# Fine halves of the adjacency by an accumulating transfer, epsilon on its diagonal blocks, one addition of b2

### What is the reference?

```python
# layer 0: GCN on nodes 0..24 in five groups, two convolutions each, fused by a softmax
# layer 1 (the MLP)
agg = epsilon * h + adj @ h
m = agg @ W1 + b1                                  # 512 wide
m = silu(m * rsqrt(mean(m * m) + 1e-6) * rms_weight)
x = x + m @ W2 + b2
# layer 2
xn = layernorm(h) * gamma + beta
A = s_out[:, None] * adj * s_in[None, :]           # from column and row sums of adj
x = x + softplus(xn @ W_self + (xn - A @ xn) @ W_neigh)
# layer 3
x = x + relu((d[:, None] * adj * d[None, :]) @ (h @ W.T + b))
```

### What was edited?

It has four parts, and moves a few instructions to make room for them.

- The fine halves of tiles 1, 3, 2, 5 and 6 are no longer subtracted by VectorE. ScalarE writes the negative of the rounded tile into `adjL` (`negative_hi`), and a transfer of 512 KB from `raw` to `adjL`, issued by GpSimd, adds the tile to it (`lo_transfer`). VectorE keeps tiles 4, 7 and 0.
- Layer 1's aggregation is split for tiles 4 and 7 alone, where it was split for 3, 4 and 5. Its split matmuls start on the coarse half without waiting for the fine one.
- Epsilon no longer has matmuls of its own, except for block 1: VectorE adds `epsI` to the diagonal block of each of the other tiles, into `looped` (`with_epsilon`), and PE takes these 128 columns from `looped` and the rest from where it took them before (`beside`, `looped_part`). A half that has a diagonal block falls into up to three matmuls with the same number of columns.
- b2 is added to all 1,024 columns of x at once, at the MLP's head.

```diff
-SPLIT = [3, 4, 5]
+SPLIT = [4, 7]
-LOWS = [3, 4, 5, 0, 1, 2, 6, 7]
+LOWS = [4, 7, 0]
+LOADED = [1, 3, 2, 5, 6]
...
+            def looped_part(j, g, stop):
+                pe.wait_ge(looped_done, LOOPED.index(j) + 1)
+                return mm(blk(acc1[g], j % HB), blk(h1, j), looped[:, j, :], start=False, stop=stop)
...
-            def a1_split(j, gs=(0, 1)):
+            def a1_split(j):
+                pe.wait_ge(hi_ready, HIGHS.index(j) + 1)
+                pe.wait_ge(h1_hi, SPLIT.index(j) + 1)
+                pe.wait_ge(h1_lo, SPLIT.index(j) + 1)
+                for g in (0, 1):
+                    for c in beside(j, g):
+                        mm(acc1[g][:, c], blk(h1H, j), half(adjH[:, j, :], g)[:, c], start=False, stop=False)
+                        mm(acc1[g][:, c], blk(h1L, j), half(adjH[:, j, :], g)[:, c], start=False, stop=False)
+                looped_part(j, j // HB, False)
                 pe.wait_ge(lo_ready, LOWS.index(j) + 1)
...
+                    if j in LOADED:
+                        pe.wait_ge(lo_in[j], 16)
...
-            for k in EARLY:
-                eps_tile(k)
+            eps_tile(1)
             layer0_support()
-            a1_split(3)
-            for k in LATE:
-                eps_tile(k)
+            a1_tile(3, 0)
+            a1_tile(3, 1)
             layer0_spread()
             a1_split(4)
-            for j in (6, 7):
+            for j in (5, 6):
                 a1_tile(j, 0)
                 a1_tile(j, 1)
-            a1_split(5, (0,))
-            eps_tile(0)
+            a1_split(7)
             a1_tile(0, 0)
-            a1_split(5, (1,))
             a1_tile(0, 1)
...
-                    a2_fine(0, [(0, 3, 4)[k - 5]], False)
+                    a2_fine(0, [(1, 3, 4)[k - 5]], False)
...
+            def negative_hi(j):
+                act.wait_ge(adj_in[j], 16)
+                a(adjL[:, j, :], raw[:, j, :], ACT.Copy, scale=-1.0).then_inc(negative, 1)
...
+            negative_hi(1)
             split_hi(3)
+            negative_hi(3)
             split_hi(4)
...
             split_hi(7)
+            negative_hi(2)
             act.wait_ge(ln1_shift, 3)
             relu1(0)
             split_hi(0)
+            negative_hi(5)
...
             square(2)
+            negative_hi(6)
             hidden_copy(1)
...
+                    own = blk(raw[:, j, :], j)
+                    v.tensor_tensor(looped[:, j, :], own, epsI[:, :], ALU.add).then_inc(looped_done, 1)
...
-            v.tensor_tensor(by_block(x[:, D:]), by_block(x[:, D:]), over(b2bc, NB - 1), ALU.add).then_inc(x_b2, 1)
...
-            v.tensor_tensor(blk(x, 0), blk(x, 0), b2bc, ALU.add).then_inc(x_b2, 1)
-            split_lo(0)
+            v.tensor_tensor(by_block(x[:, :]), by_block(x[:, :]), over(b2bc, NB), ALU.add).then_inc(x_b2, 1)
...
-                if k in (5, 6):
-                    split_lo(k - 4)
+                if k == 5:
+                    split_lo(0)
...
-            split_lo(6)
             v2_low(NB - 1)
-            split_lo(7)
...
+            def lo_transfer(j):
+                pool.wait_ge(adj_in[j], 16)
+                pool.wait_ge(negative, LOADED.index(j) + 1)
+                gp.dma_start(adjL[:, j, :], raw[:, j, :], accum_op=ALU.add).then_inc(lo_in[j], 16)
...
             pw(rs1[:, 0:1], ve1[:, 0:1], 1).then_inc(ln1_pow, 1)
+            for j in (1, 3, 2, 5):
+                lo_transfer(j)
...
             mean_square_root(2)
+            lo_transfer(6)
```

More of the change, by code:

```diff
@@ L169, in build @@
         hi_ready, lo_ready, summed_whole = sem("adj_hi"), sem("adj_lo"), sem("rows_summed")
+        looped_done = sem("diagonal_with_epsilon")
+        negative, lo_in = sem("adj_negative"), [sem("adj_lo_in_%d" % j) for j in range(NB)]
         summed = [sem("left_summed"), sem("right_summed")]
@@ L254, in split_mm, with beside @@
                 return mm(dst, sL, mH, start=False, stop=stop)
+            def looped_part(j, g, stop):
+                pe.wait_ge(looped_done, LOOPED.index(j) + 1)
+                return mm(blk(acc1[g], j % HB), blk(h1, j), looped[:, j, :], start=False, stop=stop)
+            def beside(j, g):
+                if j // HB != g or j not in LOOPED:
+                    return [slice(0, HALF)]
+                at = (j % HB) * P
+                return [c for c in (slice(0, at), slice(at + P, HALF)) if c.stop > c.start]
             def a1_tile(j, g):
@@ L259, in a1_tile @@
                 pe.wait_ge(h1_done, ORDER.index(j) + 1)
-                last = mm(acc1[g][:, :], blk(h1, j), half(raw[:, j, :], g), start=j == ORDER[0], stop=j == ORDER[-1])
+                with_eps = j in LOOPED and j // HB == g
+                for c in beside(j, g):
+                    last = mm(acc1[g][:, c], blk(h1, j), half(raw[:, j, :], g)[:, c], start=j == ORDER[0],
+                              stop=j == ORDER[-1] and not with_eps)
+                if with_eps:
+                    last = looped_part(j, g, j == ORDER[-1])
                 if j == ORDER[-1]:
                     last.then_inc(a1_mm, 1)
-            def a1_split(j, gs=(0, 1)):
+            def a1_split(j):
[3 more added lines that the diff above has]
+                for g in (0, 1):
+                    for c in beside(j, g):
+                        mm(acc1[g][:, c], blk(h1H, j), half(adjH[:, j, :], g)[:, c], start=False, stop=False)
+                        mm(acc1[g][:, c], blk(h1L, j), half(adjH[:, j, :], g)[:, c], start=False, stop=False)
+                looped_part(j, j // HB, False)
                 pe.wait_ge(lo_ready, LOWS.index(j) + 1)
[L267 to L270, removed]
+                for g in (0, 1):
+                    for c in beside(j, g):
+                        mm(acc1[g][:, c], blk(h1H, j), half(adjL[:, j, :], g)[:, c], start=False, stop=False)
             def eps_tile(k):
@@ L878, in _, with with_epsilon @@
             v.tensor_scalar(epsI[:, :], ident[:, :], eps[:, 0:1], None, ALU.mult).then_inc(eps_ready, 1)
+            def with_epsilon(j, n=1):
+                for i in range(n):
+                    dve.wait_ge(adj_in[j + i], 16)
+                if j == LOOPED[0]:
+                    dve.wait_ge(eps_ready, 1)
+                if n == 1:
+                    own = blk(raw[:, j, :], j)
+                    v.tensor_tensor(looped[:, j, :], own, epsI[:, :], ALU.add).then_inc(looped_done, 1)
+                else:
+                    own = raw[:].rearrange("p k n -> p (k n)")[:, 0:(NB - 1) * (N + P)].rearrange("p (k c) -> p k c", c=N + P)
+                    v.tensor_tensor(looped[:, j:j + n, :], own[:, j:j + n, 0:P], over(epsI[:, :], n), ALU.add
+                                    ).then_inc(looped_done, n)
+            with_epsilon(2)
             v.tensor_copy(wn[:, D:], ident[:, D - 1:])
@@ L881, in _ @@
             v.tensor_copy(fold[:, D - 1:], beta).then_inc(fold_done, 1)
-            dve.wait_ge(l1_b2_in, 16)
-            dve.wait_ge(h1_done, NB - 1)
-            v.tensor_tensor(by_block(x[:, D:]), by_block(x[:, D:]), over(b2bc, NB - 1), ALU.add).then_inc(x_b2, 1)
+            for k in SPLIT:
+                h1_low(k)
             dve.wait_ge(l0_c1, 1)
@@ L890, in _ @@
             v.tensor_scalar(h10[:], h10[:], 0.0, None, ALU.max).then_inc(l0_h10, 1)
-            for k in SPLIT:
-                h1_low(k)
-            split_lo(3)
+            with_epsilon(3)
+            add_half(1, 0)
+            add_half(1, 1)
             dve.wait_ge(b1_hi, 1)
@@ L915, in _ @@
             ln1_moments([0], 2)
-            split_lo(5)
+            with_epsilon(7)
+            split_lo(7)
             ln1_shift_of([0], 2)
+            with_epsilon(0)
             dve.wait_ge(w1_hi, 1)
```

24 lines of the change are left out of this document (14 added, 10 removed).

### Where does the old version spend its time?

The page is one execution under the profiler, slowest core; times in us unless marked ns, Lnnn a source line. Parts: engine busy times, 40 slices in busy tenths (PEclk is TensorE's granted clock), DMA queues, the critical chain, the costliest instruction groups (busy, mean ns, idle before and its releaser), DMA issues.

```text
span 92.6 us, 1620 instructions; the slowest of 8 cores (91.5 to 92.6 us)
## 1 busy us (share of the span) xinstructions
PE 84.2 (91%) x486; PEld 65.8 (71%) x486; DVE 72.7 (78%) x250; ACT 53.8 (58%) x124; POOL 27.1 (29%) x58
## 2 busy tenths in 40 slices
PE   3999999989996999999999997899999979999940
PEld 3576577768742469887978766669899768879830
DVE  5735986789997997898879997977749997784871
ACT  0092987369840748758777863564359798732110
POOL 0053210000006005647467695743000610700000
PEclk9999999999999999999999999999999999999998
DMA  0979999999993000000000000000000000000131
GB/s 16 219 208 279 288 283 346 349 302 356 202 178 118 0 0 0 4 0 0 7 0 0 0 4 0 0 0 4 7 0 0 0 0 7 0 0 0 57 113 57
DMA packets 4550, 7.88 MB, mean 85 GB/s; under 512 B 406, under 2 KB 2875, under 8 KB 4542
## 3 DMA queue, kind: packets, MB, share of 16 engines
q1 hardware_dynamic: 3694, 7.37, 27.7%
q10 hardware_dynamic: 848, 0.41, 2.0%
HBM read 7.25 MB, written 0.52 MB: 84 GB/s over the span
## 4 chain that ended last, share of the span: by engine, by line
PE 49%; DVE 11%; POOL 7%; ACT 4%; issue 3%; DVEq 0%; ACTq 0%; POOLq 0%
PE mlp L367 5%; PE acc L251 5%; PE acc L254 5%; PE acc L252 4%; PE acc L394 4%; POOL rs L1154 4%; PE acc L386 3%; PE turn L357 3%; DVE rowsum L782 3%; PE acc L383 3%; PE hid L251 2%; PE acc L260 2%; PE acc L348 2%; PE hid L254 2%; PE hid L252 2%
## 5 line engine op out<-in xcount | busy, mean ns | idle before, releaser
L1154 POOL TENSOR_TENSOR rs<-ve,power 128x2 f32<-128x2 f32 (+3 forms) x7 | 6.5, 923 | 33.6 <-DVE ve L796 20.4
L251 PE MATMUL acc<-adjH,v2H 128*128 128x256 f32 (+1 forms) x30 | 11.1, 371 | 1.8 <-DVE adjL L761 1.1
L761 DVE TENSOR_TENSOR adjL<-raw,adjH 128x1024 fp32r<-128x1024 f32 x8 | 9.7, 1216 | 1.0 <-ACT adjH L584 1.0
L584 ACT ACTIVATE adjH<-raw 128x1024 fp32r<-128x1024 f32 x8 | 8.4, 1047 | 3.5 <-DMA raw<-in_adjT 3.5
L254 PE MATMUL acc<-adjH,v2L 128*128 128x256 f32 (+1 forms) x30 | 10.3, 342 | 0.0
L252 PE MATMUL acc<-adjL,v2H 128*128 128x256 f32 (+1 forms) x30 | 10.0, 334 | 0.0
L260 PE MATMUL acc<-raw,h 128*128 128x512 f32 x20 | 9.8, 602 | 0.0
L247 PE MATMUL turn<-still 128*128 128x512 f32 x22 | 8.2, 528 | 1.4 <-DVE still L811 1.4
L367 PEld LDWEIGHTS mlp<-weights,sT 128*128 128x128 f32 x64 | 7.7, 191 | 2.3 <-ACT sT L694 2.3
L367 PE MATMUL mlp<-weights,sT 128*128 128x128 f32 x64 | 8.9, 283 | 0.0
L251 PEld LDWEIGHTS acc<-adjH,v2H 128*128 128x128 f32 x30 | 5.7, 189 | 4.0 <-DVE adjL L761 2.2
(11 more groups left out here) (195 smaller groups left out, 206.4 us busy)
## 6 DMA issues: line engine op xcount, KB each, us to landing
raw<-in_adjT SPq DMA_DIRECT2D x8, 512.0 KB, 14.3
w<-in_w SPq DMA_DIRECT2D x2, 640.0 KB, 10.9
weights<-in_weights SPq DMA_DIRECT2D x1, 448.0 KB, 18.6
out<-w SPq DMA_DIRECT2D x3, 128.0 KB, 1.8
x<-in_x ACTq DMA_DIRECT2D x1, 256.0 KB, 3.8
w<-in_L_gnn_W SPq DMA_DIRECT2D x1, 256.0 KB, 15.3
rows<-in_rows SPq DMA_DIRECT2D x1, 256.0 KB, 17.7
x<-in_x SPq DMA_DIRECT2D x1, 192.0 KB, 4.1
```

Of the source, the lines that this page charges most:

```text
L251: mm(dst, sH, mH, start=start, stop=False)
L584: a(adjH[:, j, :], raw[:, j, :], ACT.Copy, accum_out=deg[:, NB + j:NB + j + 1]).then_inc(hi_ready, 1)
L761: v.tensor_tensor(adjL[:, j, :], raw[:, j, :], adjH[:, j, :].bitcast(F32), ALU.subtract).then_inc(lo_ready, 1)
L1154: return gp.tensor_tensor(dst, src, power[0:dst.shape[0], 0:n], ALU.pow)
```

### What were the times without the change?

| What | Value |
|---|---|
| median of 3 runs | 96.56 us (95.11 to 97.89) |
| profiled execution, time | 94.42 us |
| its span, slowest core (the others 91.5 to 92.4) | 92.6 us |
| busy PE / PEld / DVE / ACT / POOL | 84.2 / 65.8 / 72.7 / 53.8 / 27.1 us |
| fine halves by VectorE, 8 of 1.22 us | 9.7 us |
| coarse halves by ScalarE, 8 of 1.05 us | 8.4 us |
| DMA moved | 7.88 MB, nearly all before 30 us |

### What happened to the run time?

The kernel now needs 1.4% less time.

The changed kernel takes 94.97 us in the median of 20 runs (93.37 to 100.78), beside 95.61 for 20 runs of the kernel before (94.58 to 98.78). The comparison gives a ratio of **0.9864, 95% interval 0.9822 to 0.9906**: 1.3 us less, within 2%. The forecast was 95.0 us and 1.6%.

The account below looks back on a forecast made before the run. PE has the largest share, but DVE's queue and the chain through node block 0 decide up to 33.78 us. The third hidden matmul's 1.55 us, all else nil, off the runs' median of 96.56 gives 95.0 us; range 92.9 to 97.6.

Parts of the forecast that it names:

- power first: Rival, block 0's layer norm: POOL's power starts ahead of DVE's subtraction, hidden matmul 2.0 us earlier, 94.6 us; chance 0.27.
- The bound: Whole kernel: a change of VectorE's work pays ahead of 33.8 us and hardly behind 58.2.
- Part 1: DVE ahead of layer 0's output: "o", the first instruction finishing layer 0, starts at 23.98, 1.66 us earlier.
- Part 2: From "o" (layer 0's finishing instruction) to the first hidden matmul: PE's third hidden matmul comes 1.55 us earlier.
- The negative of tile 5: On ScalarE ahead of its copy of the aggregate: PE waits about 0.8 us for that copy, at no price.
- Part 3: The MLP: same PE matmuls; b2 at its head and tile 6's negative cost nil, at most 0.1 us.
- Part 4: GpSimd's five transfers: issues of 1.3 us each, hidden; four fit in 5.35 us ahead of the first mean square.
- The slower rival: GpSimd's issues cost 2.5 us each, ending late at the first mean square: 3.1 us slower, 99.7 us; chance 0.17.
- the stretching: In the late-issues case, each GpSimd issue sits out a two-input DVE instruction of some 1.2 us besides its own 1.3.
- The landing: Rival: a transfer lands too late for PE's fine matmuls, at 10 us each 9 - 1.55 slower, 104 us; chance 0.04.
- Part 5: Other fine halves, in round 6 of the MLP loop and behind the loop, leave DVE: they bring nothing.

Follow-up runs that it names:

- b2_early: The changed kernel with b2 added where it was before (blocks 1 to 7 early, block 0 at the MLP's head): ratio 0.9916 to the kernel before.
- eps_matmuls: The changed kernel with epsilon as eight matmuls again and without VectorE's additions on diagonal blocks: ratio 1.0034 to the kernel before.
- late_fine_loaded: The kernel before with transfers alone, for its five late fine halves (tiles 1, 2, 6, 7 and 0): ratio 1.0159 to the kernel before.
- late_fine_ring: The kernel before with transfers for its five late fine halves and a descriptor scratch of 4096 instead of 1024: ratio 0.9953 to the kernel before.
- fine0_transfer: The changed kernel with tile 0's fine half made by a transfer too and a descriptor scratch of 4096: ratio 0.9893 to the kernel before.

### Why the prediction came out as it did

**The number**, 94.97 for 95.0, came so close by luck. The forecast took 1.55 us off the 96.56 of three runs; over 20 runs the same kernel has 95.61, so that the base was 0.95 too high, and the gain is 1.3 by the ratio and 0.64 from median to median. The low end of the range took 2.2 us for "power first", which the rivals price at 2.0; nothing hangs on that.

**The bound** and the place of the gain held: all of it lies ahead of the third hidden matmul, and from there the kernel is 0.1 slower, not faster.

**Part 1** held: "o" 1.75 earlier in the medians (25.20 to 23.45), where 1.66 was forecast. Its account of b2 was incomplete. It dated VectorE's start by raw tile 3, which on two of the six cores is not waited for, and gave late b2 no price; by b2_early it is worth 0.86 at "o" and 0.65 at the third hidden matmul, by way of VectorE's queue and of layer 0's relu and PE.

**Part 2** is where steps failed. The size came out, 1.55 forecast and 1.69 measured in the medians (33.66 to 31.97), but not by the steps given; that is luck. The power slipped in first, the rival that had 0.27: from "o" to the shift it took 4.12 us, where it was 4.51 before and 4.71 with the addition that the forecast put there, so the shift gained 2.14 and not 1.46 (medians, 29.71 to 27.57). The negative of tile 5 cost PE 0.14 (31.07 to 31.21) and not 0.8, since the relu of block 0 had come at 28.20 where 28.9 was forecast. And of the 2.14 only 1.69 reached the third hidden matmul. 0.20 of the difference is VectorE's addition for tile 0, which the forecast had: the low half starts 3.07 us behind the shift before and 3.27 after (core 3), where VectorE's own work fills that time. The rest is PE, on cores like core 0, where it is 3.71 and VectorE waits for the copy of PE's sums.

The sentence that failed is "Epsilon and the splits therefore save PE time that is not on the path here". I had dated PE's end at 31.1, by block 0's relu and with the change in, and seen that it came ahead of 32.65; PE's own queue, which sets that end, I had not added up, nor put the epsilon matmuls back into it. With them the third hidden matmul comes 1.0 later on core 3 of eps_matmuls, 1.28 by the medians, and with that most of the gain goes. What the splits of tiles 4 and 7 instead of 3, 4 and 5 brought by themselves was not tried.

**Part 3** held: the first MLP output starts 5.80 behind the third hidden matmul for 5.70 before; "at most 0.1" was forecast.

**Part 4** came to the right end over a wrong price. An issue cost 0.95, not 1.3, but the fourth waited 2.42, which neither the sum nor a rival had: 3.75 + 2.42 = 6.17 us, and GpSimd started 1.3 earlier than forecast (27.33 for 28.6) since the power was short. The mean square came at 33.57 with its input at 33.48. The slower rival priced issues that end late, but by stretching; late_fine_loaded shows such lateness, 0.40 at the MLP's first output, by another mechanism. For the stretching, the rule of the Trainium skill (SBUF — State Buffer, SBUF: two separate sides), that two-input DVE work shuts out only GpSimd instructions that read SBUF, agrees with the trace: three issues took 0.95 each while VectorE ran two-input instructions back to back. The landing was never near: 9.0 us at most on core 3, where each half landed 18 us or more ahead of its first use.

**Part 5**: "they bring nothing" holds for the changed kernel (36.7 for 36.6). It does not hold in general: without subtractions in rounds 5 and 6 late_fine_ring needs 0.5 less between these rounds (36.2 for 36.6 over the whole stretch), while fine0_transfer, without the one in round 5, got back 0.2.

### What carries over to other kernels?

Where two engines run side by side to the same point, a saving on one of them is priced by where the other ends, and each saving must be taken out again by itself to see what the time would be: here one part was worth nothing alone and the other 0.3 us of span, and together they made 1.6. Of transfers that GpSimd issues, count not only the issue but how many fit before the first has landed, for the queue stands still at the next one.

### What did the runs show of the hardware?

- **Descriptor space.** With a scratch of 1024, three accumulating transfers of 512 KB were issued one behind the other and the fourth waited 2.2 to 2.9 us, on each of ten cores until 0.25 us after the first had landed; with 4096 four took 3.75 us without a wait.
- **Accumulating transfers.** SBUF to SBUF, 512 KB, they landed 5.0 to 9.0 us after their issue on core 3 of the changed kernel (median 6.8). Four issued without a wait landed some 2.7 us apart, the last 11.1 us after its issue (late_fine_ring, core 3).
- **A tenth of a microsecond of order.** GpSimd's power of one column took 0.59 when it began 0.10 ahead of VectorE's two-input subtraction and 1.52 when it began 0.10 behind it (the latter in the kernel before and in eps_matmuls). By the Trainium skill (SBUF — State Buffer, SBUF: two separate sides) whichever starts first holds the shared port for its whole instruction and the other waits. The trace agrees where the power is the later one; it does not where the subtraction is, which took its usual 1.22.
